# State-space layers of a metaformer block: input turned tile by tile, projected blocks spread over three slots, skip term on TensorE

### What does this kernel compute?

```python
def _mamba2_block(h, wi, cw, cb, dtb, a_log, d_skip, nw, wo):
    zxbcdt = jnp.einsum('blc,pc->blp', h, wi)
    z = zxbcdt[..., :D_INNER]                       # D_INNER = 512
    xBC = zxbcdt[..., D_INNER:D_INNER + CONV_DIM]   # 512 + 2 * 64
    dt = jax.nn.softplus(zxbcdt[..., -NHEADS:] + dtb)
    xBC = silu(causal_conv4(xBC, cw) + cb)
    xs, Bm, Cm = ...                                # 8 heads of 64; state size 64
    dA = jnp.exp(dt * -jnp.exp(a_log))
    def step(s, inp):
        s = s * dA_t[:, :, None, None] + (dt_t[:, :, None] * x_t)[..., None] * B_t[:, None, None, :]
        y = jnp.einsum('bhps,bs->bhp', s, C_t)
    y = ys.swapaxes(0, 1) + d_skip[:, None] * xs
    y = y.reshape(B, L, D_INNER) * jax.nn.silu(z)
    y = y * jax.lax.rsqrt(jnp.mean(y * y, axis=-1, keepdims=True) + EPS) * nw
    return jnp.einsum('bld,cd->blc', y, wo)
```

### What was edited?

D is loaded by channel, and a diagonal matrix of D/2 is built for each block of 128 channels. TensorE adds the skip term into INTRA with four matmuls against these, where GpSimd had multiplied x by D and added the term from the state. ScalarE's copy of x falls away; x times dt reads the turned x from its bank at once. The h of the next step is turned one tile per slot through INTRA and copied by ScalarE, where one slot had turned all four through INTER and GATE. The five blocks are projected in slots 0 (B and C), 1 (x0, x1, x2) and 2 (x3), before in slots 1 (three) and 2 (two). On ScalarE and VectorE, tanh of z and its gating, the take-ins, the taps of the convolution and the activations change places. The core of the diff:

```diff
+            def turn_tile(a):
+
+                if a.l == 0:
+                    pe.wait_ge(S["h_scaled"], a.c * (QUADS * QUAD) + a.k + 1)
+                else:
+                    pe.wait_ge(S["h_written"], a.home * (QUADS * QUAD) + a.done)
+                pe.wait_ge(S["y3_ready"], a.slots(2))
+                pe.sem_inc(passed["pe"], 1)
+                for k in range(KC):
+                    mm = nc.tensor.transpose(INTRA[:, k * P:(k + 1) * P], h_in[:, a.i, k * P:(k + 1) * P], ident[:, :])
+                mm.then_inc(S["tile_turned"], 1)
...
                 pe.wait_ge(S["mix_ready"], a.slots())
                 pe.wait_ge(S["y3_ready"], a.slots())
                 pe.sem_inc(passed["pe"], 1)
+
+                for m in range(XM):
+                    nc.tensor.matmul(INTRA[:, m * P:(m + 1) * P], x_act[a.q][:, m, a.i, :], d_diag[:, a.l, m, :], start=(m == 0), stop=False,
+                                     skip_group_check=True)
                 for h in range(HEADS):
-                    mm = nc.tensor.matmul(INTRA[:, h * HD:(h + 1) * HD], mix[:, h, :], x_dt[:, h, :], start=True, stop=True)
+                    mm = nc.tensor.matmul(INTRA[:, h * HD:(h + 1) * HD], mix[:, h, :], x_dt[:, h, :], start=False, stop=(h == HEADS - 1),
+                                          skip_group_check=True)
                 mm.then_inc(S["intra_done"], 1)
...
                     drain = k > 0 or begun
                     if drain:
-                        pe.wait_ge(S["x_copied"], a.slots())
                         pe.wait_ge(S["xdt_ready"], a.slots())
                         turn_y(before)
 
-                    if a.i == 1:
-                        pe.wait_ge(S["hT_ready"], ahead.steps())
-                    elif a.i == 2:
+                    if a.i == 2:
                         pe.wait_ge(S["dt_raw_ready"], ahead.steps())
                     elif a.i == 3:
                         pe.wait_ge(S["factors_ready"], ahead.steps())
                     from_state(a)
 
                     if a.i == 1:
-                        pe.wait_ge(S["hT_ready"], ahead.steps())
+                        pe.wait_ge(S["chunk_in"], ahead.chunks(0))
                     elif a.i == 2:
-                        pe.wait_ge(S["chunk_in"], ahead.chunks(2))
+                        pe.wait_ge(S["chunk_in"], ahead.chunks(3))
                     else:
                         pe.wait_ge(S["z_gated"], a.slots())
                     project_gate(to_come)
+                    if drain:
+                        pe.wait_ge(S["tile_ready"], a.slots(-1))
                     from_chunk(a)
                     if drain:
                         project_out(before)
                         inter_bank_free(a)
                         pe.sem_inc(passed["pe"], 1)
                         project_dt(ahead, INTER)
-                        project_bc(ahead, LO)
-                        project_x(ahead, 0, HI)
+                        project_x(ahead, 0, LO)
+                        project_x(ahead, 1, HI)
                     elif a.i == 2:
                         inter_bank_free(a)
                         sum_decays(ahead)
-                        project_x(ahead, 2, HI)
                         project_x(ahead, 3, LO)
                     prepare(to_come, drain)
+                    if drain:
+                        turn_tile(before)
                     if a.i == 1:
-                        pe.wait_ge(S["chunk_in"], ahead.chunks(1))
+                        pe.wait_ge(S["chunk_in"], ahead.chunks(2))
                     elif a.i == 2:
                         pe.wait_ge(S["chunk_in"], ahead.chunks(4))
                     span_of(to_come)
                     if a.i == 0:
-                        if a.j == 0:
-                            pe.wait_ge(S["h_normed"], a.c * 2 + 2)
-                        elif a.j == 3:
-                            pe.wait_ge(S["h_normed"], a.c * 2 + 3)
-                        else:
-                            pe.wait_ge(S["h_scaled"], a.c * (QUADS * QUAD) + QUAD * a.j)
-                        inter_bank_free(a)
+                        if drain:
+                            pe.wait_ge(S["tile_ready"], a.slots())
                         gate_bank_free(a)
                         pe.sem_inc(passed["pe"], 1)
-                        turn_h(ahead)
+                        project_bc(ahead, GATE)
                     elif a.i == 1:
                         gate_bank_free(a)
                         pe.sem_inc(passed["pe"], 1)
-                        project_x(ahead, 1, GATE)
+                        project_x(ahead, 2, GATE)
                     to_state(a)
...
+            def copy_tile(a):
+                act.wait_ge(S["tile_turned"], a.slots(1))
+                nc.scalar.copy(hT[a.q][:, :, a.i, :], INTRA[:, 0:C].rearrange("p (k t) -> p k t", k=KC)).then_inc(S["tile_ready"], 1)
...
                     before = At(c, k - 1)
-                    if a.i == 3:
-                        tanh_chunk(ahead, 4)
                     if k > 0 or begun:
                         copy_yT(before)
+                    if a.i == 2:
+                        dt_logs(ahead)
+                    tanh_z(to_come)
+                    if a.i == 2:
+                        tanh_chunk(ahead, 1)
                     if k > 0 and before.l == 0:
                         scale_h(before)
                     if a.i == 1:
-                        dt_logs(ahead)
-                        take_in(ahead, 0, LO)
-                        take_in(ahead, 1, HI)
+                        tanh_chunk(ahead, 0)
+                        take_in(ahead, 1, LO)
+                        take_in(ahead, 2, HI)
                     elif a.i == 2:
                         decay_factors(ahead)
+                        take_in(ahead, 4, LO)
                         tanh_chunk(ahead, 2)
-                        take_in(ahead, 3, HI)
-                        take_in(ahead, 4, LO)
-                    tanh_z(to_come)
-                    copy_x(to_come)
-                    if a.i == 1:
-                        tanh_chunk(ahead, 0)
+                    elif a.i == 3:
+                        tanh_chunk(ahead, 4)
+                    copy_b(to_come)
+                    if k > 0 or begun:
+                        copy_tile(before)
                     square(a)
                     if a.i == 2:
                         tanh_chunk(ahead, 3)
                     spans(to_come)
                     if a.i == 0:
-                        copy_hT(ahead)
+                        take_in(ahead, 0, GATE)
                     elif a.i == 1:
-                        tanh_chunk(ahead, 1)
-                        take_in(ahead, 2, GATE)
+                        take_in(ahead, 3, GATE)
...
-            def add_skip(a):
-                pool.wait_ge(S["skip_ready"], a.slots())
-                pool.wait_ge(S["y1_ready"], a.slots())
-                nc.gpsimd.tensor_tensor(x_skip[a.u][:, :], x_skip[a.u][:, :], y[a.u][:, :], ALU.add).then_inc(S["y2_ready"], 1)
-
-            def skip(a):
-                pool.wait_ge(S["x_copied"], a.slots())
-                nc.gpsimd.tensor_tensor(x_skip[a.u][:, :], x_tok[a.u][:, :], d_half[:, a.l, :, :].rearrange("p h e -> p (h e)"), ALU.mult)\
-                    .then_inc(S["skip_ready"], 1)
...
-                    add_skip(a)
                     if a.e == 1:
                         decay_state(a)
-                    skip(to_come)
...
+            def write_tile(a, nxt):
+
+                if a.i == 0:
+                    dve.wait_ge(S["ln_rstd"], a.c * QUADS + a.q + 3)
+                dve.wait_ge(S["tile_turned"], a.slots(-3))
+                dve.sem_inc(passed["dve"], 1)
+                nc.vector.tensor_scalar(h_in[:, a.i, :], x_tile(a.q, a.i, nxt), in_mv[:, a.i, 0:1], in_rstd[:, a.i:a.i + 1], ALU.subtract, ALU.mult)\
+                    .then_inc(S["h_written"], 1)
...
+            def tap(a, o, k):
+                if k == 0:
+                    dve.wait_ge(S["chunk_in"], a.chunks(o))
+                    dve.wait_ge(S["halo_in"], a.steps())
+                    dve.sem_inc(passed["dve"], 1)
+                else:
+                    dve.wait_ge(S[f"conv{k}"], a.chunks(o))
+                m = (o - 1) % CHUNKS
+                nc.vector.scalar_tensor_tensor(out=block_of(a, o), in0=raw[:, o, :, k:k + P], scalar=cw[:, a.l, m, k:k + 1], in1=block_of(a, o),
+                                               op0=ALU.mult, op1=ALU.add).then_inc(S[f"conv{k + 1}"], 1)
...
             def times_dt(a, begun=True):
-                dve.wait_ge(S["x_copied"], a.slots())
+                dve.wait_ge(S["x_turned"], a.slots())
...
             def finish(a):
-                dve.wait_ge(S["y2_ready"], a.slots())
+                dve.wait_ge(S["y1_ready"], a.slots())
                 dve.wait_ge(S["intra_done"], a.slots())
                 dve.sem_inc(passed["dve"], 1)
```

(117 more changed lines are left out.)

### Where does the old version spend its time?

One profiled execution on the slowest core, in us unless ns is written; L12 is line 12 of the kernel. 1 busy time (PEld: TensorE's weight loads), 2 busy tenths in 40 slices (PEclk: granted clock), 3 DMA queues, 4 the chain that ended last, 5 costly groups with the idle time before them and its releaser, 6 DMA issues. The chain is left out here.

```text
span 5072.9 us, 53422 instructions
## 1 busy us (share of the span) xinstructions
PE 4069.3 (80%) x16373; PEld 2520.9 (50%) x16373; DVE 3060.6 (60%) x4585; ACT 1340.8 (26%) x2497; POOL 1928.0 (38%) x1382
## 2 busy tenths in 40 slices
PE   6999999999999998899978322204888759999999
PEld 3555555555555554466655222102444436666666
DVE  5667676767676767444545799996777722222122
ACT  3444444444444443222222000000000012222222
POOL 3555455545555554000000398825787500000000
PEclk9999999999999999999967655556998879999999
DMA  3000000000000000111100100010001110000000
GB/s 100 5 5 5 5 5 5 7 5 5 5 5 5 5 5 5 40 46 37 29 7 0 66 17 0 0 8 6 7 7 7 5 34 13 8 8 8 8 8 12
DMA packets 91647, 71.14 MB, mean 14 GB/s; under 512 B 34326, under 2 KB 85338, under 8 KB 90970
## 3 DMA queue, kind: packets, MB, share of 16 engines
q1 hardware_dynamic: 80090, 65.10, 4.5%
q0 software_dynamic: 11264, 2.91, 0.9%
HBM read 49.88 MB, written 9.44 MB: 12 GB/s over the span
## 5 line engine op out<-in xcount | busy, mean ns | idle before, releaser
L1933 PE MATMUL se_b<-se_spread,se_is_lane 128*128 128x512 f32 (+1 forms) x1056 | 466.3, 582 | 112.6 <-DVE se_spread L1856 112.6
L2221 DVE SCALAR_TENSOR_TENSOR m_z<-m_by,m_gate_in,m_z 128x256 f32<-128x256 f32 x256 | 123.9, 484 | 672.9 <-PE m_by L2133 672.9
L624 POOL TENSOR_TENSOR x_skip<-x_tok,d_half 128x512 f32<-128x512 f32 x129 | 164.1, 1272 | 781.5 <-ACT x_tok L518 781.5
L2124 PE MATMUL m_bh<-m_tokT,gs_w 128*128 128x512 f32 x1024 | 453.5, 596 | 0.0
L2133 PE MATMUL m_by<-gs_w,m_hid 128*128 128x256 f32 x2048 | 452.5, 379 | 0.0
L2133 PEld LDWEIGHTS m_by<-gs_w,m_hid 128*128 128x128 f32 x2048 | 386.6, 190 | 65.3 <-issue 15.3
L745 DVE SCALAR_TENSOR_TENSOR x_act<-raw,cw,x_act 128x512 f32<-128x512 f32 x396 | 368.8, 932 | 44.4 <-ACT x_act L473 35.0
L1933 PEld LDWEIGHTS se_b<-se_spread,se_is_lane 128*128 128x128 f32 x1056 | 204.0, 208 | 306.7 <-issue 306.7
L269 PE MATMUL bank<-hT,w_in 128*128 128x512 f32 x660 | 309.9, 609 | 26.4 <-DVE z_gate L760 26.4
L2189 ACT ACTIVATE m_hid<-m_bh,gs_b 128x512 f32<-128x512 f32 x256 | 175.9, 687 | 509.2 <-PE m_bh L2124 509.2
L2124 PEld LDWEIGHTS m_bh<-m_tokT,gs_w 128*128 128x128 f32 x1024 | 194.0, 191 | 223.4 <-issue 220.8
(11 more groups left out here) (335 smaller groups left out, 7754.8 us busy)
## 6 DMA issues: line engine op xcount, KB each, us to landing
m_w<-in_W SPq DMA_DIRECT2D x32, 512.0 KB, 4.2
bc_act<-bc SPq DMA_DIRECT2D x132, 64.0 KB, 2.1
X<-in_x SPq DMA_DIRECT2D x8, 1024.0 KB, 11.0
out<-X SPq DMA_DIRECT2D x16, 512.0 KB
gs_edge<-in_edges SPq DMA_DIRECT2D x1, 4096.0 KB
te_b_word<-in_edges SPq DMA_DIRECT2D x1, 4096.0 KB, 22.3
gs_w<-in_W SPq DMA_DIRECT2D x8, 512.0 KB
se_src_row<-gs_src_rows,se_src_at POOLq DMA_INDIRECT x176
```

The lines of the kernel that those rows point to most:

```text
L1933: mm = nc.tensor.matmul(bank[i][:, 0:w], is_lane[u][:, c, :], row[:, o:o + w], start=False, stop=False, skip_group_check=True)
L2124: mm = nc.tensor.matmul(bank_h[g % 2][:, :], w1[:, e, k, m * P:(m + 1) * P], tokT[:, k, :], start=(k == 0), stop=(k == KC - 1))
```

### What were the times without the change?

| | us |
|---|---|
| median of 3 runs | 5074.4 (5073.57 to 5074.94) |
| the profiled execution, its time | 5074.7 |
| its span | 5072.9 |
| TensorE (PE) busy over the span | 4069.3 |
| VectorE (DVE) busy | 3060.6 |
| GpSimd (POOL) busy | 1928.0 |
| ScalarE (ACT) busy | 1340.8 |

### Faster or slower?

The edit cost 1.5% of the run time.

The changed kernel took 5148.1 us (5145.4 to 5150.2, 4 runs) against 5074.0 us before: ratio 1.0146, 95% interval 1.0128 to 1.0163. It is slower by 74 us. The profiled execution has a span of 5145.2 us.

A forecast was written before the change was run, and what follows sets the result against it. The prediction took TensorE as the bound: 5074 us before, less 112 us of waits returned, plus 118 us of new diagonal matmuls, gives 5080 us, range 5036 to 5125.

The forecast's parts named there:

- TensorE sets the pace: State-space stage: TensorE is the bound, busy 459.75 us of a 500 us stretch, against VectorE 352 and GpSimd 263.
- The price of the diagonal matmuls, 0.92 us per slot, 118 us: Every slot: four 128-column fp32 matmuls, eight passes at 0.115 us, add 0.92 us on TensorE, 118 us over 128 slots.
- Which waits go: TensorE's waits: z's gating (24.1 us) and before the gate projection go; take-in waits before span matmuls shrink to half or less.
- 112 us returned, with some 1.4 us of idleness left per step: TensorE over 32 steps: of some 4.9 us idle per step about 1.4 remains, so 3.5 x 32, or 112 us, returned.
- The residual wait mostly stays: TensorE's residual wait (16.8 us in one row): output projection to next use of its bank is hardly changed in distance.
- The way to a faster kernel that the forecast named: Whole stage: nearly every wait goes, residual's too, 157 us back against 118 added, about 5035 us; faster by over 0.2%: 0.35.

### Why was the prediction right or wrong?

The forecast was 5080 us, 5036 to 5125, as a sum of 118 us of new TensorE work and 112 us of waits returned. The measured time, 5148.1 us, lies outside, 68 us above it. The main cause of the slowdown is this pair: the four matmuls per slot with D's diagonal cost their full 114 us on the engine that sets the stage's pace, and the rest of the change returned only some 40 us of TensorE's waits, mainly since one operation of ScalarE was put behind a wait. With that operation alone put back ahead of the wait the kernel took 5096.4 us.

- **TensorE sets the pace: right.** It was busy 92% of a 500 us stretch of the stage before and 95% after. GpSimd's load fell from 263 to 147.5 us of that stretch and gained little: with the skip term alone moved from GpSimd to TensorE, in the old order, TensorE's waits fell by 18 of 150 us and the kernel took 5166.3 us.
- **The price of the diagonal matmuls, 0.92 us per slot, 118 us: right.** It is 0.89 us, start to start, 114 us. The forecast had put it between passes of 64 and of 256 columns, close to the first.
- **Which waits go: right for three.** These are waits of TensorE for ScalarE and VectorE. The wait for z's gating and the one before the gate projection are gone (24.1 and 27.8 us over the stretch from 100 to 1900 us); the one for ScalarE's take-ins of projected blocks, before the span matmuls, fell to a third (46.6 to 15.8).
- **112 us returned, with some 1.4 us of idleness left per step: this step failed.** The waits of TensorE that the trace names fell by 61.5 us, not 112, and its clock took back 21 us of that. I read which old waits the change would end, but did not follow each engine's new order for waits that it would start. In slot 3, ScalarE's tanh of block 4, which stood first, was moved behind the scaling of h. That scaling waits for TensorE's output projection, and TensorE's very next work, the turning of the next step's x, needs the block: a wait of some 2.5 us in each step of the first layer. In the second layer, which has no such scaling, it is mostly 0.97. With this tanh alone moved ahead of the scaling the kernel took 5096.4 us: 52 us of the 68 that the forecast missed. The other 16 are waits too: with the tanh ahead 91.5 us came back, still not 112, while the matmuls cost 4 us less than forecast.
- **The clock was not in the sum at all.** After these gaps of some 2.5 us the granted clock fell to 0.50 (1.2 GHz of 2.4) for 3 to 7 us, in 12 of the 16 places, 48 us in all. When two unused matmuls filled the gap, and the activation came as late as ever, the clock stayed at 1.00 and the kernel took 5127.0 us, so some 21 us were the clock's and 31 the wait's. The Trainium skill, page "TensorE: Matmul & The Clock Gate", section "HAM oscillation — how this bites in real kernels", prices such a stretch at its length times 1 - 1.2/2.4, that is half. By that rule, an estimate, 48 us cost 24; the 21 measured agree.
- **"The residual wait mostly stays": wrong in the trace, right in substance.** This is TensorE's wait until VectorE has added the projected output to the residual, which frees its bank. At the end of slot 3 it disappeared (16.8 us before), but only since the new wait came ahead of it and hid it. With the tanh ahead, and VectorE's activation of block 4 ahead of its two operations on y as well, the new wait was gone, the residual's came back at 13.3 us, and the time did not move (5098.1 us).
- **The way to a faster kernel that the forecast named, nearly every wait gone, 5035 us: not reached.** Even with the tanh put ahead, 59 of 150 us of waits remain, and 113 us of matmuls less the 91.5 us returned leave a loss: ratio 1.0039. With the four matmuls left out as well the kernel took 5007.7 us, so the new order, with the work that GpSimd and ScalarE lose, is worth some 65 us, and it is the matmuls that make the whole a loss.

### What carries over to other kernels?

A wait on an engine that is not the bound still costs when something the bound needs stands behind it in the same queue: for every operation that a change moves, ask what the operation ahead of it waits for, and who waits for what is behind. Work put on an engine that is busy 92% of the time cost its full length here, 0.89 us in each slot; waits that a new order returns have to be counted with those that it starts, and a wait that ends may only uncover the next one, so price the second-latest releaser too. A gap on TensorE can cost more than its length: here 1.8 us more of waiting in each of 16 gaps cost some 31 us, and the half clock behind them some 21 us more, so look at the granted clock beside the waits.

### What did the runs show of the hardware that was not expected?

- The clock also fell behind shorter gaps. With the tanh ahead and the skip term left out, a wait of 1.97 us was followed by span matmuls of 1.50 and 1.91 us a pair, where they take 1.02 elsewhere. In that kernel 14 of the second layer's 16 waits were 1.87 to 1.98 us, and behind five of these the clock fell to the half, for 3.4 us each. With waits of 0.73 and about 1 us (the tanh ahead, all else in place) it stayed at 1.00.
- Some of VectorE's work became faster when GpSimd did less. The convolution's taps, both inputs in SBUF, took 938 ns in the mean before (shortest 734, median 752, longest 1641). With the skip term alone moved from GpSimd to TensorE, and all orders as before, it was 857 ns (median 752 again, longest 1416). The weighing of the spans, on the same engine, with one input in PSUM, stayed (1218 and 1217 ns). The Trainium skill, page "SBUF — State Buffer", section "Who interferes with whom", says that a VectorE instruction with two SBUF inputs contends with a GpSimd instruction that reads SBUF; the two rows agree. That this gave any time is not shown; VectorE is not the bound here.
